# Attention: the masked queries move from four multiplies on GpSimd per sequence to four activations on ScalarE

**Profile.** How to read it: one execution, slowest core, us unless ns; L and a number is a source line. 1 busy time by engine, 2 the same in 40 slices (tenths; PEclk the granted TensorE clock), 3 DMA queues, 4 the chain that set the end, 5 groups by cost and what they waited for, 6 DMA issues and landing times.

```text
span 635.9 us, 20649 instructions
## 1 busy us (share of the span) xinstructions
PE 511.5 (80%) x7218; PEld 452.7 (71%) x7219; DVE 430.4 (68%) x1504; ACT 273.1 (43%) x623; POOL 357.5 (56%) x401
## 2 busy tenths in 40 slices
PE   0899875999999779999989898989700999999920
PEld 0666545999999568788778787887600999999920
DVE  5766662666666767787889797676543566666747
ACT  0444111444344236556666555655610344444404
POOL 8777774766566432323374656653668456656630
PEclk9999996999999769999999898999955899999965
DMA  9511221223322221120112111111112232323259
GB/s 272 205 47 55 64 75 51 72 67 89 85 80 78 80 79 37 36 69 20 53 53 56 49 24 48 37 37 45 36 46 75 64 85 82 83 76 93 79 146 277
DMA packets 60137, 49.37 MB, mean 78 GB/s; under 512 B 8736, under 2 KB 53536, under 8 KB 59936
## 3 DMA queue, kind: packets, MB, share of 16 engines
q1 hardware_dynamic: 51872, 31.51, 18.7%
q0 software_dynamic: 8192, 16.86, 8.1%
HBM read 23.55 MB, written 20.59 MB: 69 GB/s over the span
## 4 chain that ended last, share of the span: by engine, by line
PE 53%; DVE 19%; issue 9%; POOL 8%; DMA 6%; SPq 2%; ACT 2%; DVEq 0%; POOLq 0%; ACTq 0%
PE PS L606 16%; PE PS L620 7%; POOL xs_rows L438 5%; DVE MB L1367 5%; DVE X L1339 5%; PE PS L692 4%; PE PS L862 4%; PE PS L698 3%; PE PS L595 3%; POOL ys_rows L453 2%; DMA ys_rows<-YO,XS 2%; PE PS L828 2%; PE PS L570 2%; DMA XS<-xs_rows 2%; PE PS L688 2%
## 5 line engine op out<-in xcount | busy, mean ns | idle before, releaser
L453 POOL DMA_INDIRECT ys_rows<-YO,XS x136 | 131.4, 966 | 92.4 <-issue 53.4
L606 PE MATMUL PS<-XST,WG 128*128 128x128 f32 x1088 | 152.5, 285 | 0.0
L438 POOL DMA_INDIRECT xs_rows<-XN,IDX x120 | 117.0, 975 | 39.1 <-issue 34.2
L606 PEld LDWEIGHTS PS<-XST,WG 128*128 128x128 f32 x1088 | 135.9, 196 | 4.0 <-issue 0.2
L1264 DVE TENSOR_TENSOR AV<-PS,GA 128x256 f32<-128x256 f32 x136 | 57.8, 425 | 89.4 <-ACT GA L938 45.8
L1367 DVE TENSOR_REDUCE MB<-PS 128x8 f32<-128x1024 f32 x64 | 78.0, 1218 | 35.9 <-PE PS L688 35.9
L938 ACT ACTIVATE GA<-PS 128x256 f32<-128x256 f32 x136 | 52.1, 383 | 97.2 <-PE PS L606 97.0
L692 PE MATMUL PS<-QM,K 32*128 32x128 f32 x1024 | 78.3, 291 | 17.6 <-DVE MB L1367 16.6
L620 PE MATMUL PS<-EXP,AV 128*128 x544 | 84.2, 278 | 1.3 <-DVE AV L1264 1.2
L692 PEld LDWEIGHTS PS<-QM,K 32*128 32x128 f32 x1024 | 66.0, 193 | 23.4 <-issue 23.4
L620 PEld LDWEIGHTS PS<-EXP,AV 128*128 128x128 f32 x544 | 72.6, 194 | 1.9 <-issue 1.9
(11 more groups left out here) (189 smaller groups left out, 881.2 us busy)
## 6 DMA issues: line engine op xcount, KB each, us to landing
XS<-xs_rows SPq DMA_DIRECT2D x136, 64.5 KB, 1.8
VM<-VM SPq DMA_DIRECT2D x32, 128.0 KB, 2.3
XN<-ys_rows SPq DMA_DIRECT2D x16, 256.0 KB, 5.4
YG<-ys_rows SPq DMA_DIRECT2D x14, 256.0 KB, 2.9
EXP<-experts SPq DMA_DIRECT2D x1, 3072.0 KB, 11.3
ys_rows<-YO,XS POOLq DMA_INDIRECT x136, 2.2
X<-x SPq DMA_DIRECT2D x4, 512.0 KB, 6.0
xs_rows<-XN,IDX POOLq DMA_INDIRECT x120
```

The lines of the kernel that those rows point to most:

```text
L438: pool.indirect_dma_start(xs, bass.IndirectOffsetOnAxis(ap=IDX[:, place, c, i:i + 1], axis=0), XN[:, c, place, i, :], None).then_inc(scatt ...
L453: pool.indirect_dma_start(ys, bass.IndirectOffsetOnAxis(ap=XS[:, r, D:D + 1].bitcast(U32), axis=0), YO[:, r, :], None).then_inc(ys_out[r], 16)
L606: ins = pe.matmul(HPS[r % 2][:, c * P:(c + 1) * P], WG[r % 2][:, c * P:(c + 1) * P], XST[r % 2][:, :], start=True, stop=True)
```

**Starting point.**

| what | value |
|---|---|
| median of 3 runs | 635.79 us (634.56 to 640.15) |
| the profiled execution: its time; its span | 637.76 us; 635.9 us |
| busy share of the span | TensorE 80%, VectorE 68%, GpSimd 56%, ScalarE 43% |
| mean granted TensorE clock | 0.918 of full speed |
| stretch 212 to 456 us (attention), busy | TensorE 219.46, VectorE 190.30, ScalarE 139.39, GpSimd 111.97 us |
| chain that ended last, between 255 and 470 us | VectorE maxima L1367 11.9%, TensorE L692 10.4%, L698 8.1% |

**Computes.**

```python
    q, k, v = x @ Wq.T + bq, x @ Wk.T + bk, x @ Wv.T + bv     # 16 heads of 8, chunks of W = 64 tokens
    scores = einsum('bcqhd,bckhd->bchqk', qc, kc) * scale      # a chunk sees itself and the chunk before
    attn = softmax(where(valid, scores, -1e9), axis=-1)
    out = einsum('bchqk,bckhd->bcqhd', attn, vc).reshape(B, L, D) @ Wo.T + bo
```

**Patch.** GpSimd's `mask_queries` and its calls go. ScalarE gets a `mask_queries` of its own, called in `stage` right behind its evictions of `QS` and `K`: for each of the four heads of a strip one activation reads the 256 queries of the sequence and writes them, scaled by that head's column of the mask, into the sequence's two slots of `QM`. The wait of the `QS` eviction on `qm_ready` goes, and the new function waits for `r2_done` (the transposed scores that last read the `QM` slots).

```diff
--- before.py
+++ after.py
@@ -457,8 +457,6 @@
                     result(s // XRING, s % XRING)
                     if ph == 0 and s == 3:
                         attention_scales(DENSE)
-                    if ph == 0 and s == 14:
-                        mask_queries(0)
                 with pool.Fori(WRITTEN[ph], PHASE_SLOTS[ph] // XRING) as i:
                     for r in range(XRING):
                         result(i, r)
@@ -470,18 +468,6 @@
             for h in range(PARTS):
                 part_scales(h)
 
-
-            def mask_queries(s):
-
-                pool.wait_ge(q_ready, s + 1)
-                for a in range(TS):
-                    t = s * TS + a
-                    need(pool, r2_done, t - QRING + 1)
-                    for h in range(2):
-                        q = QS[:, s % 2, a * P + h * W:a * P + (h + 1) * W]
-                        ins = pool.tensor_tensor(QM[:, t % QRING, h, :, :], q.unsqueeze(1).broadcast_to([P, HQ, W]),
-                                                 HMASK.unsqueeze(2).broadcast_to([P, HQ, W]), ALU.mult)
-                    ins.then_inc(qm_ready, 1)
 
             def attention_scales(g):
 
@@ -508,8 +494,6 @@
                 pool.tensor_tensor(RT["shift"][:, :], RT["mean"][:, :], RT["rstd"], ALU.mult).then_inc(shift_ready, 1)
 
             def attend(i):
-                if i % TS == 0 and seq(i // TS + 1):
-                    mask_queries(i // TS + 1)
                 if i == 0:
                     attention_scales(1)
                     output_bias(0)
@@ -974,6 +958,17 @@
             def probabilities(t, half):
                 return act.activation(PT[t % 2][:, 2 * half:2 * half + 2, :], PS[:, 2 + 2 * half:4 + 2 * half, :], ACT.Exp)
 
+            def mask_queries(s):
+
+                act.wait_ge(q_ready, s + 1)
+                need(act, r2_done, TS * (s + 1) - QRING)
+                first = TS * s % QRING
+                for h in range(HQ):
+                    ins = act.activation(QM[:, first:first + TS, :, h, :],
+                                         QS[:, s % 2, :].rearrange("p (t r q) -> p t r q", t=TS, q=W),
+                                         ACT.Identity, scale=HMASK[:, h:h + 1])
+                ins.then_inc(qm_ready, TS)
+
             def stage(i, bank=M0):
 
                 s, odd = (i + 1) // TS + 1, (i + 1) % TS
@@ -986,10 +981,10 @@
                         act.copy(XAT[:, :], bank[:, L:2 * L]).then_inc(xat_ready, 1)
                 elif seq(s):
                     act.wait_ge(qk_done, s + 1)
-                    need(act, qm_ready, TS * (s - 1))
                     act.activation(QS[:, s % 2, :], bank[:, 0:L], ACT.Identity, bias=BQS[:, :], scale=SCALE)\
                         .then_inc(q_ready, 1)
                     act.activation(K[:, s % KRING, :], bank[:, L:2 * L], ACT.Identity, bias=BK[:, :]).then_inc(k_ready, 1)
+                    mask_queries(s)
 
             def normalised(dst, t, st, a):
                 return act.activation(dst, X[:, t, :], ACT.Identity, bias=st["shift"][:, a:a + 1], scale=st["rstd"][:, a:a + 1])
```

**Effect.** Change in run time: -2.2%.

| | median, us | range, us |
|---|---|---|
| before | 635.84 (10 runs) | 632.78 to 640.15 |
| after | 622.62 (10 runs) | 620.09 to 624.18 |

The ratio is 0.9778, 95% interval 0.975 to 0.9806: 13.2 us faster, where 637 us had been forecast. The profiled executions have spans of 635.9 and 620.0 us.

What follows compares the result with a forecast made beforehand. Attention was taken to be bound by TensorE's score rounds and VectorE's maxima. Mostly hidden ScalarE time and cancelling expert-loop effects added 0 to 3 us: 637 us, 632 to 643 in 8 of 10, within 1% 0.80.

Steps and rivals of the forecast that it cites:

- nothing is won by taking the multiplies off GpSimd: Attention: GpSimd makes the masked copies a whole pass before TensorE reads them, so removing them there wins nothing by itself.
- a gain over 1%: Whole kernel: faster by over 1% would need GpSimd's freed 38 us to matter; chance 0.08.
- The strongest way to the other side: Each new ScalarE operation takes nearer 0.8 us than 0.5, adding 15 us: 651 us; slower by over 1% had 0.12.
- ScalarE's side: Attention, every other pass: four new activations take 1.5 to 2.4 us, likeliest 1.9, in 1.77 us of idling, likeliest fully hidden.
- cost of 0 to 3 us in sum: Whole kernel: attention's delay, 3 us at the upper bound, with the first expert loop's gain and loss cancelling.
- the first expert loop: Removing GpSimd's 2.62 us of masks gains about 1 us; masks on ScalarE can hold TensorE about 0.9 us; these cancel.

**Why the prediction was wrong.**

**The cause.** GpSimd's 64 masked multiplies (38.4 us) held up VectorE, and VectorE was on the path: its maxima and sums alternate with TensorE's score rounds. Beside the multiplies, the weighted sums of the expert results (two SBUF inputs, 0.35 us alone) mostly took 0.70 us each, about one passing per multiply, and an operation on four elements per partition took 1.86 us instead of 0.16. With only the multiplies put back, writing to a tile that nobody reads, the kernel took 637.66 us instead of 622.62, and VectorE's busy time rose from 414.7 to 431.0 us (430.4 before the change). With only GpSimd's waits put back it took 623.63 us, so GpSimd's waiting was not it. With memsets of nearly the same length in place of the multiplies, four weighted sums beside them took 1.13 us, against 2.23 beside the multiplies, and the kernel 627.33 us.

So 10.3 of the 15.0 us go with GpSimd's reading of SBUF (from 627.33 to 637.66). The other 4.7 stay when it only writes for as long. In that trace they lie mainly where the output bias's add, which GpSimd does later behind the memsets, holds VectorE up (8.1 us of longer operations beside it, against 1.6 in the changed kernel), and in one copy held by the memsets; this part was read from the trace and not tried alone.

**The step that failed.** The prediction said that nothing is won by taking the multiplies off GpSimd, because no listed wait of TensorE is on them, GpSimd itself sat idle for the queries, and a gain over 1% would need GpSimd's freed 38 us to matter. It looked for the multiplies in the list of waits only. A held operation is not listed there: it starts, is counted as busy, and is only longer. What the runs showed in its place: the multiplies cost 15.0 us, at least 10.3 of them by making VectorE's operations longer, and that GpSimd had idle time before them changed nothing. The evidence lay in the profile of before, in the weighted sums (ns min/median/max) and in two pieces of the chain:

```profile
L1339 DVE SCALAR_TENSOR_TENSOR X<-YG,CW,X x56: 335/347/1368, 217.5 to 370.1; 128x128 f32<-128x128 f32 x56
```

```profile
277.00 2.23 DVE X L1339 x4
...
280.29 1.13 DVE X L1339 x4
```

Their mean of 479 ns is far above the median on a single shape, and four of them stood in the chain with 2.23 us in one place and 1.13 in another. The difference of two top router logits (DL<-TOP, four elements per partition, 0.16 us elsewhere) stood in it with 1.86. VectorE had 19% of the chain, so its durations had to be looked at.

The Trainium skill has the rule, on the page "SBUF — State Buffer", section "Who interferes with whom": a VectorE instruction with two SBUF inputs contends with a GpSimd instruction that reads SBUF, and not with one that only writes it. These traces agree for such instructions: four sums took 2.23 us beside multiplies and 1.13 beside memsets.

**The strongest way to the other side.** It was put on slow ScalarE operations (0.8 us each, 651 us). They have a mean of 0.50 us each and took 1.70 for four in a row; that way was no danger.

**What held: ScalarE's side.** 1.5 to 2.4 us for four activations, likeliest 1.9, were forecast; 1.70 was measured, in a gap of 1.77. The forecast cost of 0 to 3 us in sum is borne out: with ScalarE's activations and GpSimd's multiplies both in place the kernel is 1.0027 (1.0002 to 1.0052) times the kernel before.

**What held: the first expert loop.** The prediction set about 1 us gained, where GpSimd's masks delay a send and then TensorE, against about 0.9 us lost to ScalarE's masks. TensorE's wait of 0.76 us is gone, a later one of 0.28 that the profile puts down to no engine is gone too, and a wait of 0.35 us for ScalarE came. The first maxima start at 212.06 instead of 212.40 us. In single profiles of the kernels with the multiplies, the waits or the memsets put back, they start between 212.7 and 213.5, so a difference this small shows only that nothing large was won or lost here.

**The sum as it should have been.** To the 0 to 3 us added belongs a term that the prediction put at nothing: VectorE's held time. Its six groups of two-input operations lost 17.6 us of busy time in attention, and VectorE as a whole 15.7; the loop from the first to the last maxima lost 15.6. Part of the held time stood beside the bias adds and not beside the multiplies: 5.1 us before, 1.6 after. Nearly all of the held time was paid for here, since the maxima that TensorE waits for stand behind it in VectorE's order. In the memset kernel less was: VectorE was busy 6.9 us longer than in the changed kernel, for 4.7 us of time.

**To carry to other kernels.**

Compare an operation's mean duration with its median and its longest, one shape at a time: the same shape at two durations (here 0.35 and 0.70 us) is a sign that another engine may hold it, and the list of waits does not say so. Before judging an engine's work free because it is off the chain, look at what the engines on the chain do in the same microseconds, above all GpSimd reading SBUF beside VectorE operations with two SBUF inputs. Moving such work to ScalarE paid here, where ScalarE had a gap as long as the work (1.77 us for 1.70).

**What the runs showed of the hardware beyond that.**

- VectorE could be held for longer than one GpSimd operation: the operation on four elements took 1.86 us while single multiplies took about 0.6, so several multiplies in a row went ahead of it. The weighted sums were held less: about one passed with each multiply.
- A GpSimd operation's recorded duration alone does not tell whether it holds: four weighted sums kept their 1.13 us beside a GpSimd power of 8 elements per partition that ran 1.65 us (at 305.70 us of the memset kernel).
- GpSimd's writing was not harmless to every VectorE operation: a copy of 128x512 within SBUF, one input, took 2.64 us beside memsets, where the median of its kind is 0.43, while 26 weighted sums beside memsets took at most 0.36.
- Two SBUF inputs were not needed beside the bias add: XN<-CN, which adds a constant to one SBUF tensor, took 1.52 us at 353.34 us of the memset kernel, where the add is recorded from 353.54 for 1.28.
- Holds could begin before the recorded start of the GpSimd operation: in the kernel before, a sum of router logits at 413.77 us took 1.84 us and ended with a bias add that is recorded from 414.29 for 1.29. An indirect send is recorded until 414.27. Whether it or the add held the sum was not tried; records on GpSimd are rough.
